# Causal attention: the values matmuls of two steps issued together at every second step

**Profile.** The page is one execution under the profiler, slowest core; times in us unless marked ns, Lnnn a source line. Parts: engine busy times, 40 slices in busy tenths (PEclk is TensorE's granted clock), DMA queues, the critical chain, the costliest instruction groups (busy, mean ns, idle before and its releaser), DMA issues.

```text
span 351.3 us, 5461 instructions; the slowest of 8 cores (345.3 to 351.3 us)
## 1 busy us (share of the span) xinstructions
PE 318.4 (91%) x1898; PEld 183.9 (52%) x1898; DVE 245.8 (70%) x512; ACT 186.5 (53%) x370; POOL 91.0 (26%) x122
## 2 busy tenths in 40 slices
PE   5895399967988999999999999999999999999884
PEld 1271258543544655556566555656655565565452
DVE  6013358749899887788888788877767618945864
ACT  1030413254445486764858776575877656655513
POOL 9700322132221400024330003332000323512532
PEclk9999579989999999999999999999999999999999
DMA  6999796996010080000000000100000000000001
GB/s 144 233 207 167 171 127 148 125 174 77 5 45 2 3 195 2 1 2 24 26 25 24 1 2 0 47 3 2 2 0 2 0 5 1 2 32 30 3 0 60
DMA packets 12347, 18.57 MB, mean 53 GB/s; under 512 B 1696, under 2 KB 5664, under 8 KB 12320
## 3 DMA queue, kind: packets, MB, share of 16 engines
q1 hardware_dynamic: 11808, 18.09, 26.2%
q10 hardware_dynamic: 512, 0.13, 0.2%
HBM read 8.39 MB, written 2.62 MB: 31 GB/s over the span
## 4 chain that ended last, share of the span: by engine, by line
PE 68%; DVE 14%; SPq 7%; DMA 5%; issue 2%; ACT 2%; POOL 1%; ACTq 0%; POOLq 0%; DVEq 0%
PE psum L720 20%; PE psum L691 18%; PE psum L742 18%; SPq L529 7%; DVE tops L1015 6%; DMA k_st<-parts_k 4%; PE psum L649 3%; PE psum L660 2%; DVE psum L1010 1%; PE psum L825 1%; PE psum L784 1%; PE psum L758 1%; PE psum L795 1%; PE psum L801 1%; DVE shifted L980 1%
## 5 line engine op out<-in xcount | busy, mean ns | idle before, releaser
L894 ACT ACTIVATE probs<-psum 128x512 f32<-128x512 f32 (+4 forms) x302 | 155.2, 557 | 86.7 <-PE psum L720 80.4
L1015 DVE TENSOR_REDUCE tops<-psum 128x2 f32<-128x1024 f32 x96 | 113.6, 1222 | 22.2 <-PE psum L691 21.9
L720 PE MATMUL psum<-q_st,k_st 128*128 128x512 f32 (+7 forms) x432 | 119.5, 350 | 3.7 <-issue 3.0
L691 PE MATMUL psum<-k_st,q_st 126*128 126x512 f32 (+1 forms) x320 | 103.5, 411 | 9.2 <-DVE tops L1015 4.4
L720 PEld LDWEIGHTS psum<-q_st,k_st 128*128 128x128 f32 x432 | 73.8, 189 | 66.4 <-ACT probs L894 42.1
L1157 POOL TENSOR_TENSOR probs<-probs,cut 128x256 uint32<-128x256 uint32 x64 | 48.4, 760 | 140.0 <-ACT probs L894 136.2
L1010 DVE CUSTOM_DVE_ANT_0 psum<-psum,edge 128x256 f32<-128x256 f32 (+1 forms) x128 | 68.0, 586 | 21.4 <-PE psum L691 20.8
L742 PE MATMUL psum<-probs,v_st 128*17 128x512 f32 (+7 forms) x864 | 79.6, 440 | 1.2 <-POOL probs L1157 1.1
L691 PEld LDWEIGHTS psum<-k_st,q_st 126*128 126x128 f32 x320 | 55.3, 195 | 30.7 <-issue 9.8
L742 PEld LDWEIGHTS psum<-probs,v_st 128*17 128x17 f32 x864 | 14.4, 95 | 21.9 <-ACT probs L894 9.6
L649 PE MATMUL psum<-xT,w_k 128*128 128x512 f32 x32 | 17.0, 668 | 1.5 <-DMA xT<-in_x_t 1.5
(11 more groups left out here) (79 smaller groups left out, 179.8 us busy)
## 6 DMA issues: line engine op xcount, KB each, us to landing
k_st<-parts_k SPq DMA_DIRECT2D x24, 256.0 KB, 8.0
q_st<-q_parts SPq DMA_DIRECT2D x36, 64.0 KB, 2.4
xT<-in_x_t SPq DMA_DIRECT2D x4, 512.0 KB, 13.1
q_parts<-parts_q SPq DMA_DIRECT2D x3, 512.0 KB, 6.1
xqT<-in_xq_t SPq DMA_DIRECT2D x2, 512.0 KB, 11.2
x_res<-in_x_own SPq DMA_DIRECT2D x1, 1024.0 KB, 6.5
q_st<-parts_q SPq DMA_DIRECT2D x6, 128.0 KB, 9.2
out<-result SPq DMA_DIRECT2D x3, 256.0 KB, 2.2
```

The source lines that it names most:

```text
L691: last = nc.tensor.matmul(slot(item)[:, half, :keys], q_st[:TOP_ROW, n % QBUFS, p, half, at:at + P], k[:TOP_ROW, pair, kc * CH:kc * CH + k ...
L720: last = nc.tensor.matmul(slot(use)[:, 0, at * cols:(at + 1) * cols], k[:, pair, kb * P:(kb + 1) * P], q_st[:, n % QBUFS, p, half, columns ...
L894: nc.scalar.activation(probs[:, s % PROBS, h + 1 - n:h + 1, columns(s)], slot(use)[:, 0, :n * cols].rearrange("p (h q) -> p h q", h=n), AC ...
L1015: last = nc.vector.tensor_reduce(top, slot(item), AX_X, ALU.max)
```

**Old kernel.**

| | before |
|---|---|
| median of 3 runs | 354.33 us |
| the profiled execution | 353.07 us, span of its slowest core 351.3 us |
| spans of the eight cores | 345.3 to 351.3 us |
| TensorE matmuls busy | 318.4 us, 91% |
| VectorE busy | 245.8 us, 70% |
| ScalarE busy | 186.5 us, 53% |
| GpSimd busy | 91.0 us, 26% |

**Reference program.**

```python
def _L0_attn_ref(x, qw, kw, vw, ow):          # x: (4, 2048, 256), 16 heads of 16
    Q, K, V = (split_heads(x @ w, 16) for w in (qw, kw, vw))
    score = jnp.einsum('bhqd,bhkd->bhqk', Q, K) / jnp.sqrt(jnp.float32(256))
    score = score - NEG * (1.0 - causal)
    weights = jax.nn.softmax(score, axis=-1)
    attn = jnp.einsum('bhqk,bhkd->bhqd', weights, V)
    return merge_heads(attn) @ ow
...
x = _layernorm(x + _L0_attn_ref(x, ...))
x = _layernorm(x + _L0_ffn_ref(x, ...))       # a linear layer on 6-bit block-quantised x and weight
```

**Patch.** At step `first + 3`, for each even `first`, the values of steps `first` and `first + 1` are multiplied one after the other; at the steps between, none are. The plan's model of the engines follows the new order, and so does ScalarE's copy of the finished sums. LAG, the four buffers of probabilities, the banks and every matmul stay.

```diff
 LAG = 3
 PROBS = LAG + 1
+VALUES_AT = [[] for _ in range(NSTEP + LAG)]
+for first in range(0, NSTEP, 2):
+    VALUES_AT[first + LAG] += range(first, min(first + 2, NSTEP))
...
-            if h == 1 and s >= LAG:
-                pe = max(pe, weights_at[s - LAG] + SIGNAL) + HG * width_of(s - LAG) * PE_COLUMN + PV_FIXED
+            for earlier in VALUES_AT[s] if h == 1 else ():
+                pe = max(pe, weights_at[earlier] + SIGNAL) + HG * width_of(earlier) * PE_COLUMN + PV_FIXED
...
             def step(s, h):
                 if s < NSTEP:
                     scores(s, h)
-                if h == 1 and s >= LAG:
-                    values(s - LAG)
+                if h == 1:
+                    for earlier in VALUES_AT[s]:
+                        values(earlier)
...
-                if h == 1 and s - LAG in LAST:
-                    keep_sums(LAST.index(s - LAG))
+                if h == 1:
+                    for earlier in VALUES_AT[s]:
+                        if earlier in LAST:
+                            keep_sums(LAST.index(earlier))
```

**Predicted.** TensorE, its matmuls busy 91% of the span from 86.6 to 332.0 us, was taken to bound the kernel. The sum was 354.3 - 9.7 + 1.5 = 346.1 us; it predicted 346.5 us, range 340 to 353 us.

**After the run.** Change in run time: +3.8%.

The changed kernel is slower: 370.06 us median (365.9 to 378.69, 4 runs) against 356.91 us for the kernel before (4 runs); the ratio is 1.038, with a 95% interval of 1.031 to 1.045.

A forecast was written before the change was run, and what follows sets the result against it.

The forecast's parts named there:

- the passages: TensorE's switches between 128x128 score matmuls and four-column-group values matmuls: 54 of 108 go, at 0.18 us each, 9.7 us.
- all on TensorE and so on the path that sets the end: The 9.7 us saved on passages was all TensorE time, so it was claimed to shorten the path setting the end.
- The term of 1.5 us: Added 1.5 us for all stretches where a pair's second step, multiplied one step sooner, leaves exponentials and cut less time.
- the cut of the 192-wide step: In the diagonal stretch it ends at 181.14 us; the pair starts at 180.99 with 0.56 us of values, so no wait.
- The way to the other side: 512-wide pairs (1.96 us) outlast three score banks feeding ScalarE; TensorE waits about 0.3 us after each: about 370 us; slower, chance 0.04.

**Why the prediction was wrong.**

**What it got right: the passages.** It reckoned 0.18 us for each of 54 passages between the wide score matmuls and the four-column-group values matmuls, 9.7 us in all. In the trace the values blocks went from 105 to 53. The matmul ahead of a block takes 0.11 us beyond its columns at 2.4 GHz and the one behind it 0.12 us, where a score behind a score takes 0.02 us (medians of core 3, kernel before): about 0.2 us a passage and some 10 us in all, as reckoned. With pairs and everything else in its old place, the values blocks and the way into them took 77.7 us instead of 86.7 us, 9.0 us less although the waits for the cut within grew from 1.1 to 3.6 us. That this is so near the 9.7 us is chance: it leaves out the ways out and holds 2.7 us won inside the blocks, which the prediction did not have. The gain was real, and it was on TensorE.

**The step that failed: "all on TensorE and so on the path that sets the end", with only 1.5 us against it.** The sum took TensorE's work as the time and its neighbours as free. In the kernel with the pairs alone, everything outside those blocks became 20 us longer, although the ways out (the first matmul behind each block), which lie in it, took 7.4 us less (5.5 against 12.9), and the stretch of attention 10.1 us longer instead of 8 us shorter. Nor was TensorE alone on that path before: with single values and the row maxima over half of the columns the kernel took 343.03 us against 353.14, and its stretch 241.0 us against 246.1.

**The main cause: the pairs make TensorE feed VectorE unevenly, and the two slots for the score-maximum pieces can't level it.** While TensorE multiplies a 512-wide pair for 1.84 us it makes no piece, and VectorE runs dry (idle 2.05 us behind one pair). In the steps without values TensorE comes with pieces 0.72 us apart, faster than VectorE's 1.22 us each, and waits for a slot (up to 1.1 us at a time; 7.2 us in sum against 3.0 before, for the reductions of 1,024 columns). It takes its matmuls in order, so the scores behind the waiting piece wait too. What shows it: with the row maxima taken over half of the columns, pairs went from 10.1 us longer than single values to 1.1 us shorter in the stretch (239.9 against 241.0 us), though the pairs, their order and TensorE's work were the same. This shows that the loss hangs on VectorE's load; that it comes by the uneven feeding is read from the rows of the timeline, as the number of slots was not varied. The Trainium skill, "TensorE: Matmul & The Clock Gate", section "The mechanism", under "What overlaps and what doesn't", states that matmuls start and end strictly in program order and that only weight loads are pulled ahead. The trace agrees: TensorE stood idle 1.06 us at a piece that started at 196.68, and the score behind it started only at 196.99. The Trainium skill, "TensorEngine Tiling (Array Packing)", section "PSUM Bottleneck", warns that after the speedup that tiling gives TensorE, the copy out of PSUM may become the bottleneck. The tiling was the same in both kernels here, but the trace agrees in that VectorE's reading of PSUM decided between gain and loss in the stretch.

**How the profile could have told.** VectorE's average of 70% over the span hid it. In the first 44 us of the attention the kernel before has VectorE busy for 40.37 us, next to 41.16 us of TensorE (the first and third of the busy times of this window):

```profile
86.00:130.00 44.00, 41.16 (x270) 23.95 (x270) 40.37 (x83) 23.00 (x48) 9.86 (x15) 1.00 0.18 42
```

In the 120 us behind that window VectorE was busy for 32.4 to 32.9 of each 40 us. Two engines that are both nearly full, with two slots between them, have little room for a rhythm twice as coarse.

**The term of 1.5 us for all waits of the second step of a pair: too small by some 4 us.** The prediction looked at one diagonal with pieces between the scores and found no wait for the cut of the 192-wide step. On one without pieces TensorE waited 1.92 us for that very cut, as ScalarE had moved the shift rows and issued two transfers first, and 1.7 us of full-speed time went with the clock behind it. In all, waits for the cut at the values matmuls rose from 1.1 us to 6.4 us. With it goes clock: in the kernel with the pairs alone one core lost 3.4 us of full-speed time in two falls, one behind such a wait and one at a wait for an output stage. It is a second cause, not the main one: with only the steps off the diagonal paired these waits were 1.0 us, no more than before, and the kernel was still at 1.028.

**The way to the other side that it named: the right time by the wrong engine.** There ScalarE runs dry during a pair, TensorE then waits about 0.3 us for a score bank after each of 54 pairs and gains nothing on the passages, which made about 370 us. ScalarE did run dry (1.39 us), but the listed waits of TensorE for score banks were 2.2 us, 11 times at most 0.2 us, and the passages did gain. That 370 us came out is luck.

**What didn't matter, and what stays open.** The pieces that the plan moved cost 1.2% when the values stayed single (355.47 against 350.95 us), but pairs with the pieces in their old places were as slow as the changed kernel in the total (1.039 against 1.038); in the stretch they took 256.2 us, where the cores at full clock of the changed kernel took 257.5 to 260.1 us. Splitting each pair by two heads of scores left 5.5 us of loss in the stretch with hardly any wait more at the pieces or the cut; where those lie was not found. With the row maxima over half of the columns the pairs gained in the stretch and were still 2.9 us behind in the total (345.92 against 343.03 us); behind the attention a median core took 20.7 against 19.3 us, and the rest is open. Nor was it tried whether more slots for the pieces would take up the uneven feeding, or whether more delay for the second step, which needs a fifth buffer of probabilities, would give the cut its time.

**What to carry to other kernels.**

Before work is grouped to save switches on the busiest engine, look at how long the group keeps that engine from feeding each of the others, against what their buffers hold, and read the others' load stage by stage and not as an average. Here 9 us saved in the values blocks and the way into them, on an engine at 91%, came with 20 us more in the rest of the attention, mainly because its neighbour was nearly full too. Cutting the neighbour's work is a cheap experiment: it tells whether the grouping or the neighbour is at fault.

**What the runs showed of the hardware.**

- Two 512-wide values steps back to back take 1.84 us, two apart 0.98 us each: 0.12 us is saved inside the block, besides the way in and out.
- The clock can fall behind a single wait. Behind one of 1.92 us TensorE's granted clock went to the lower level for a while (0.50 in the window from 290 to 292 us), and 1.7 us of full-speed time were lost on top of the wait. Behind one of 1.97 us, 26 us later on the same core, it stayed at 1.00.
